# Hybrid convolution, attention and expert kernel: dispatch and routing placed in the expert stage, values one block later, results scaled on two engines

## The chip, the cores and the metric

The kernel is one program on one core of a Trainium2 chip. The metric is the time of one execution on the device in microseconds (us), and the time before is the median of three runs. The engines are PE (TensorE, matmuls), DVE (VectorE), ACT (ScalarE), POOL (GpSimd) and SP (SyncE, which here only issues DMAs). Each engine runs its own instructions strictly in the order in which they were written, and waits on semaphores for the others.

## What is computed

Sixteen images of 192 channels on a 32 x 32 grid (1024 tokens) pass one block of a network:

```python
x = x + conv_block(group_norm(x))            # scans over rows and columns, gate by tanh, mixed per token
t = x.reshape(B, C, H * W).transpose(0, 2, 1)
t = t + window_attention(layer_norm(t))      # 6 heads of 32, window 33, one class token
t = t + experts(layer_norm(t))
# experts(x):
scores = x @ gate_w + gate_b                 # 4 experts
probs = softmax(scores)
mask = sum(one_hot(top_k(probs, 2)))
masked = probs * mask / (sum(probs * mask) + 1e-9)
h = gelu(x @ w1[e] + b1[e])                  # 192 -> 768
y = h @ w2[e] + b2[e]                        # 768 -> 192
out = sum(masked[e] * y[e])
```

## The kernel before

The program is unrolled over the images. An image has two stages. In `attention(i)` PE, DVE and ACT walk through 11 query blocks (`NB`) of 93 queries. Block b has two halves of three heads, n = 2b and 2b+1, each with `scores(n)` (PE, L1490 and the mask L1493), the row maximum (DVE, L1064), three exponentials (ACT, L803), `turn(n)` (PE transposes, L1502), `copy_turned(n)` (DVE, L1046), and `values(n)` (PE, L1512); `normalize(b)` (DVE, L1053) closes the block. PE runs one block ahead: in step b it issues the scores of b and then the turns and values of b-1. The turned probabilities go through two PSUM banks (2 and 3) into the two halves of the tile `PT`, and the result of `values` goes to a corner of bank 2.

Attention ends with a tail: `turn_output` (L1551), `output` (L1561), `project_states(i+1)` (L1327, the convolution's first projection for the next image), `turn_tokens(i, 1)` (L1569) and `router(i, 1)` (L1577) for the second half of the tokens, with `token_rows` and `route` on DVE and `turned_tokens` (L786) on ACT.

In `experts(i, ...)` PE works through blocks of 512 dispatched tokens, all of one expert. Image 0 has no expert blocks, image 1 has one, images 2 to 15 have four each, and ten more (`experts(B)`) follow the last image. A block is six chunks of 128 hidden units, numbered n through the stage. A chunk is `ffn1` (PE, five matmuls, L1448), `gelu` (ACT, L774), `split` into a high and a low half (DVE, L1009 and L1012) and `ffn2` (PE, twelve matmuls, L1466 to L1468, and the bias L1464). `ffn2(n-1)` stands behind `ffn1(n)`. After a block's last `ffn2`, `block_out` multiplies two PSUM banks by the gates into the tile `Y` (DVE, L1036), and POOL adds `Y` to the output in memory with four indirect DMAs (`add`, L679).

Between the chunks each engine steps through two generators. `rest(i)` is the other half of the attention's end (`turn_output`, `output`, `turn_tokens(i, 0)`, `router(i, 0)`), and `conv(i+1)` is the next image's convolution: `scan`, `h1T` (L1365), four mixes of two token tiles (PE L1379 to L1391, tanh on ACT L745, DVE L980 and L981, statistics L986), the turn of the normalised tokens (L1402) and the 18 pieces of `project` (L1425 and L1434). A mix after the first waits for `mixed`, which DVE gives behind L981. Every `yield` ends a step, and a table says how many steps stand on each side of the chunk's `ffn2`:

```python
STEPS = [(1, n % 2) if n < 17 else (2, 1) for n in range(NSEL * HK)] + [(1, 1)]
```

so where a step stands among the chunks is set by the number of `yield`s (and `empty(n)`) ahead of it. Every engine has its own generators.

The dispatch of image i runs inside `attention(i)` for the tokens that `experts(i)` will take (those of image i-1): `route_exp` (ACT, the softmax's exponential, L790) ahead of the first block, `gates` (DVE, L1145 to L1162) behind block 0, `prefix` (PE, L1475, L1477) in block 2, `positions` and `schedule` (DVE, L1168 to L1210) behind block 2. `positions` gives `slots_ready`, at which POOL writes the tokens to their slots in memory (`scatter`, L664, 16 indirect DMAs). When these have landed and the schedule is ready, SP reads the slot rows and loads the experts' weights (`WB`, 1600 KB each) and the turned tokens. Attention also carries the group norm of the next image on DVE (`norm_channels` at b = 1, `norm_spread` and `norm_variance` at b = 3), which waits for that image's load `XR`, issued by ACT at the start of attention.

After image 15 there is no attention. `route_exp(B)`, `gates(B)`, `prefix(B)`, `positions(B)`, `schedule(B)` and `scatter(B)` stand between `experts(15)` and `experts(16)`.

Of the kernel before, what the change touches and what calls it, by code (L numbers as in the profile page):

```python
# [16 lines left out]
NT = T // 128  # L17
# [25 lines left out]
LINKS_0, LINKS_1, LINKS = 72, 67, 73  # L43
# [15 lines left out]
    wo_done=NP, x2_ready=NP, ln2_eps=2, ln2_rstd=2, xn2_ready=2, xn2T_done=2, xnT_ready=2,  # L59
# [5 lines left out]
BLOCK = dict(ffn1_done=HK, gelu_done=HK, hh_ready=HK, hl_ready=HK, ffn2_chunk=HK, y_ready=1, added=16 * 4)  # L65
# [8 lines left out]
def hybrid_kernel(nc, x, proj_w, y_wa, y_wb, y_scale, eye, gavg, cavg, norm_w, norm_b, g1_wT, g1_b, g2_wT, bias_row,  # L74
# [3 lines left out]
    with ctx:  # L78
# [108 lines left out]
        PICK = sb("PICK", [128, NSEL_END, E])  # L187
# [3 lines left out]
        SCHED = sb("SCHED", [128, NSEL_END, 2], I32)  # L191
# [4 lines left out]
        HF = sb("HF", [128, 2, NH])  # L196
        HHI = sb("HHI", [128, 2, NH], F16)
# [195 lines left out]
        dve_link, w_chosen, moves_begun, ends_cleared = sem("dve_link"), sem("w_chosen"), sem("moves_begun"), sem("ends_cleared")  # L393
# [44 lines left out]

        def empty(n):

            for _ in range(n):
                yield
# [15 lines left out]
        STEPS_AHEAD = 2  # L458
        STEPS = [(1, n % 2) if n < 17 else (2, 1) for n in range(NSEL * HK)] + [(1, 1)]
# [92 lines left out]
        def _(sp):  # L552
# [16 lines left out]
            def tokens(i, j):  # L569

                if j >= NSEL:
                    sp.wait_ge(f["ffn1_done"], upto("ffn1_done", i, j - XRING, HK))
                    sp.wait_ge(f["added"], upto("added", i, j - XRING, 16 * 4))
                row = sp.value_load(SCHED[0:1, j, 0:1], min_val=0, max_val=E * CAP - BS)
# [6 lines left out]
            def expert(i, j):  # L581

                if j >= 2:
                    sp.wait_ge(f["ffn2_chunk"], upto("ffn2_chunk", i, j - 2, HK))
                sp.sem_inc(w_chosen, 1)
                row = sp.value_load(SCHED[0:1, j, 1:2], min_val=0, max_val=(E - 1) * 128)
# [45 lines left out]
        def _(pool):  # L632
# [8 lines left out]
            def conv_states(i):  # L641
                rstd(i, GTR[:], GTV[:], NT, "mixln_eps", "mixln_rstd")
                pool.wait_ge(s["hs_rows_moved"], at("hs_rows_moved", i, 16 * KP))
                if not first(i):
                    pool.wait_ge(s["xn2T_done"], at("xn2T_done", i, 0))
                pool.tensor_tensor(PSPARE, PSPARE, PSPARE, ALU.mult)
# [9 lines left out]
            def scatter(i):  # L656

                if not second(i):
                    pool.wait_ge(f["added"], upto("added", i, 0))
                pool.wait_ge(s["slots_ready"], at("slots_ready", i, 0))  # L660
                pool.sem_inc(moves_begun, 1)
# [7 lines left out]
            def add(i, j, last_blocks=False):  # L669
# [5 lines left out]
                pool.wait_ge(f["y_ready"], upto("y_ready", i, j, 1))  # L675
                pool.sem_inc(moves_begun, 1)
# [6 lines left out]
            def image(i):  # L683
                if not first(i):
                    scatter(i)
# [22 lines left out]
            scatter(B)  # L708
# [5 lines left out]
        def _(act):  # L714
# [11 lines left out]
            def conv(i):  # L726
                yield from empty(5)
# [4 lines left out]
                yield from empty(2)  # L732
# [43 lines left out]

            def store(i, half):
# [14 lines left out]
            def attention(i):  # L792
                if not last(i):
                    load(i + 1)
                if not first(i):
                    route_exp(i)
# [16 lines left out]
                turned_tokens(i, 1)  # L813
                store(i, 1)

            def rest(i):

                yield from empty(2)
# [7 lines left out]
                yield  # L826

            def experts(i, *side):
                step(side, STEPS_AHEAD)
                for n in range(blocks_of(i) * HK):  # L830
                    gelu(i, *divmod(n, HK))
                    step(side, sum(STEPS[n % len(STEPS)]))
                finish(side)
# [33 lines left out]
            route_exp(B)  # L867
# [7 lines left out]
        def _(dve):  # L875
# [68 lines left out]
            def conv(i):  # L944
# [12 lines left out]
                yield from empty(2)  # L957
# [12 lines left out]
                yield  # L970
                dve.wait_ge(s["mixln_rstd"], at("mixln_rstd", i, 1))
# [4 lines left out]
                yield from empty(4)  # L976
# [38 lines left out]
            def block_gates(i, j):  # L1015
# [3 lines left out]
                                       PICK[:, j, :].unsqueeze(1).broadcast_to((128, 4, E)), ALU.mult))  # L1019
                link(dve.tensor_reduce(YG[:, wslot(i, j), :], YP[:], AX.X, ALU.add))  # L1020
# [9 lines left out]
            def block_out(i, j):  # L1030

                dve.wait_ge(f["ffn2_chunk"], upto("ffn2_chunk", i, j, HK))
                if j >= 2:
                    dve.wait_ge(f["added"], upto("added", i, j - 2, 16 * 4))
                ws = wslot(i, j)
                dve.tensor_tensor(Y[:, ws, :, :].rearrange("p (a b) c -> p a b c", a=2),  # L1036
                                  PSUM[:, 6:8, 0:2 * C].rearrange("p a (b c) -> p a b c", b=2),
                                  YG[:, ws, :].rearrange("p (a b) -> p a b", a=2).unsqueeze(3).broadcast_to(
                                      (128, 2, 2, C)), ALU.mult).then_inc(f["y_ready"], 1)

            def attention(i):
                before, following = not first(i), not last(i)

                def copy_turned(n):
                    dve.wait_ge(s["pT_done"], at("pT_done", i, n + 1))
                    dve.tensor_copy(PT[:, n % 2, :, :], PSUM[0:KS, 2 + n % 2, 0:HH * QS].rearrange(  # L1046
                        "p (h q) -> p h q", h=HH)).then_inc(s["pT_copied"], 1)

                def normalize(b):
# [4 lines left out]
                                      PSUM[0:QS, 2, O_COL:O_COL + C].rearrange("p (h d) -> p h d", h=HEADS),  # L1054
# [3 lines left out]
                for b in range(NB + 1):  # L1058
                    if following and b == 3:
                        norm_spread(i + 1)  # L1060
                    if b < NB:
# [5 lines left out]
                    if following and b == 3:  # L1067
                        norm_variance(i + 1)
                    if b >= 1:
                        copy_turned(2 * b - 2)  # L1070
                        copy_turned(2 * b - 1)
                        normalize(b - 1)
# [660 lines left out]
```

## Time and profile before

| | us |
|---|---|
| median of three runs | 3483.03 (3482.77 to 3483.20) |
| the profiled execution | 3482.49 |
| its span | 3480.60 |
| PE, DVE, ACT, POOL busy | 2801.8, 1884.1, 1060.6, 813.3 |
| one image in the steady part (2 to 13), attention to attention | 198.0 |
| of these: first score to last score, tail, expert stage | 49.7, 23.1, 125.1 |
| from the last chunk of image 15 to the first chunk of the last ten blocks | 48 |

### The profile page before, as it was taken

The numbers are of one execution on the slowest core, as the hardware profiler recorded it, in microseconds if no ns is written. First come the engines' busy times: TensorE is split into PE (matmuls) and PEld (weight loads), VectorE is DVE, ScalarE is ACT, GpSimd is POOL, SyncE is SP. The second block draws the span as 40 slices with busy tenths as digits, with TensorE's granted clock in tenths as the row PEclk, the third lists the DMA queues.
The fourth block names the chain that finished last, engine by engine and source line by source line (L and its number), as shares of the span: only waits on it lengthen the run. The fifth ranks groups of instructions, "written<-read, shape, count | busy, mean of one in ns | idle before, by whom it ended". The sixth has DMA issues, their size and how long they took to land.

```text
span 3480.6 us, 49214 instructions
## 1 busy us (share of the span) xinstructions
PE 2801.8 (80%) x17571; PEld 2029.4 (58%) x17571; DVE 1884.1 (54%) x5214; ACT 1060.6 (30%) x3287; POOL 813.3 (23%) x656
## 2 busy tenths in 40 slices
PE   0586878888888788888988888888978888888587
PEld 0455555656566565656656665656656565666354
DVE  4553545555565556556464655555465655555354
ACT  0141414242333324233333324233332424233122
POOL 0000111131222223131222223122222313122424
PEclk9686878898989899898989899898989989898799
DMA  3320103123232323223232322323232312223465
GB/s 42 102 75 13 52 18 85 50 47 95 42 88 53 94 56 80 51 52 83 58 86 58 91 59 51 81 44 88 52 95 55 90 45 54 87 41 88 104 159 113
DMA packets 272627, 241.71 MB, mean 69 GB/s; under 512 B 209020, under 2 KB 250494, under 8 KB 261760
## 3 DMA queue, kind: packets, MB, share of 16 engines
q1 hardware_dynamic: 211648, 147.17, 15.5%
q0 software_dynamic: 50880, 52.59, 9.3%
q10 hardware_dynamic: 9856, 38.80, 3.5%
q8 instruction: 141, 2.31, 0.3%
q14 instruction: 102, 0.84, 0.1%
HBM read 133.29 MB, written 73.59 MB: 59 GB/s over the span
## 4 chain that ended last, share of the span: by engine, by line
PE 55%; DVE 20%; issue 4%; ACT 3%; POOL 2%; DMA 0%; SPq 0%; DVEq 0%; POOLq 0%
PE PSUM L1448 10%; PE PSUM L1425 7%; PE PSUM L1512 6%; PE PSUM L1490 4%; PE PSUM L1466 3%; PE PSUM L1561 3%; DVE NMX L1064 3%; PE PSUM L1434 3%; PE PSUM L1467 3%; PE PSUM L1468 3%; PE PSUM L1388 2%; ACT HF L774 2%; PE PSUM L1551 2%; PE PSUM L1577 2%; DVE PSPT L1046 2%
## 5 line engine op out<-in xcount | busy, mean ns | idle before, releaser
L1448 PE MATMUL PSUM<-XT,WB 128*128 128x512 f16 x2010 | 533.7, 399 | 44.5 <-DMA META<-slots 44.5
L679 POOL DMA_INDIRECT out_dram<-Y,META x228 | 360.5, 1581 | 716.3 <-DVE Y L1036 503.2
L1009 DVE TENSOR_SCALAR HHI<-HF 128x512 f16<-128x512 f32 x402 | 173.9, 433 | 645.3 <-ACT HF L774 643.9
L803 ACT ACTIVATE PSPT<-PSUM,NMX 94x126 f32<-94x126 f32 x1056 | 366.9, 358 | 465.9 <-PE PSUM L1502 256.8
L774 ACT ACTIVATE HF<-PSUM,WB 128x512 f32<-128x512 f32 x402 | 276.1, 687 | 741.9 <-PE PSUM L1448 741.6
L1466 PE MATMUL PSUM<-WB,HHI 128*128 128x192 f16 x1608 | 409.3, 255 | 19.0 <-DVE HLO L1012 17.6
L1467 PE MATMUL PSUM<-WB,HHI 128*128 128x192 f16 x1608 | 407.7, 254 | 0.0
L1468 PE MATMUL PSUM<-WB,HLO 128*128 128x192 f16 x1608 | 407.1, 253 | 0.0
L635 POOL TENSOR_TENSOR TR<-TV,MHALF 128x4 f32<-128x4 f32 (+1 forms) x48 | 59.5, 1239 | 1248.9 <-DVE TV L887 1248.9
L1490 PE MATMUL PSUM<-KBD,QT 128*94 128x378 f32 x704 | 327.9, 551 | 18.8 <-ACT PSPT L803 17.2
L1512 PE MATMUL PSUM<-VW,PSPT 126*94 126x32 f32 x2112 | 237.9, 267 | 127.2 <-DVE PSPT L1046 125.9
L1448 PEld LDWEIGHTS PSUM<-XT,WB 128*128 128x128 f16 x2010 | 198.8, 104 | 216.1 <-DMA META<-slots 44.6
L664 POOL DMA_INDIRECT slots<-XROW,IDX x256 | 250.5, 978 | 275.6 <-issue 175.8
L1512 PEld LDWEIGHTS PSUM<-VW,PSPT 126*94 126x94 f32 x2112 | 218.4, 183 | 160.4 <-DVE PSPT L1046 159.8
L1012 DVE SCALAR_TENSOR_TENSOR HLO<-HF,HHI 128x512 f16<-128x512 f32 x402 | 278.3, 692 | 13.9
L1064 DVE TENSOR_REDUCE NMX<-PSUM 94x3 f32<-94x378 f32 x352 | 184.7, 542 | 93.0 <-PE PSUM L1493 92.9
L1466 PEld LDWEIGHTS PSUM<-WB,HHI 128*128 128x128 f16 x1608 | 164.8, 102 | 86.8 <-issue 54.1
L803 ACT ACTIVATION_READ_ACCUMULATOR PSPT<-PSUM,NMX 94x1 f32 x1056 | 209.5, 198 | 0.0
L1467 PEld LDWEIGHTS PSUM<-WB,HHI 128*128 128x128 f16 x1608 | 162.7, 101 | 28.6 <-issue 13.5
L1468 PEld LDWEIGHTS PSUM<-WB,HLO 128*128 128x128 f16 x1608 | 162.6, 101 | 0.9
L1053 DVE TENSOR_TENSOR XW<-PSUM,RDEN 94x192 f32<-94x192 f32 x176 | 62.3, 354 | 180.3 <-PE PSUM L1512 180.3
L1502 PEld LDWEIGHTS PSUM<-EYE,PSPT 94*126 94x126 f32 x1056 | 124.8, 162 | 57.9 <-issue 36.5
(265 smaller groups left out, 4639.1 us busy)
## 6 DMA issues: line engine op xcount, KB each, us to landing
WB<-weights SPq DMA_DIRECT2D x67, 1600.0 KB, 6.8
XR<-in_x ACTq DMA_DIRECT2D x16, 768.0 KB, 5.2
out_dram<-X ACTq DMA_DIRECT2D x32, 384.0 KB, 2.4
weights<-WB ACTq DMA_DIRECT2D x4, 1600.0 KB, 6.3
GUP<-TGU SPq DMA_DIRECT2D x256, 8.0 KB, 1.8
slots<-XROW,IDX POOLq DMA_INDIRECT x256, 2.4
out_dram<-Y,META POOLq DMA_INDIRECT x228, 3.6
HF<-in_w ACTq DMA_DIRECT2D x6, 384.0 KB, 4.7
```

The costliest lines, as they stand in the source:

```text
L664: pool.indirect_dma_start(slots[:, :].bitcast(I32), bass.IndirectOffsetOnAxis(IDX[:, k, t:t + 1], 0), XROW[:, t, :].bitcast(I32), None, bo ...
L679: pool.indirect_dma_start(out[:, :], bass.IndirectOffsetOnAxis(row, 0), Y[:, wslot(i, j), q, :], None, bounds_check=B * T + BS - 1, oob_is ...
L774: act.activation(HF[:, k % 2, :], PSUM[:, 4 + k % 2, :], ACT.Gelu, scale=1 / (X_UP * W_UP), bias=bias).then_inc(f["gelu_done"], 1)
L803: e = act.activation(PS[0:QS, n % 2, h, :], PSUM[0:QS, n % 2, h * KS:(h + 1) * KS], ACT.Exp, bias=NMX[:, b, n % 2, h:h + 1], accum_out=DEN ...
L1012: dve.scalar_tensor_tensor(HLO[:, k % 2, :], HF[:, k % 2, :], H_UP, HHI[:, k % 2, :], ALU.mult, ALU.subtract).then_inc(f["hl_ready"], 1)
L1064: dve.tensor_reduce(NMX[:, b, n % 2, :], PSUM[0:QS, n % 2, 0:HH * KS].rearrange("p (h k) -> p h k", h=HH), AX.X, ALU.max, negate=True).the ...
L1448: mm = pe.matmul(dst, WB[:, ws, w:w + 128], XT[:, xs, chunk, :], start=(n == 0), stop=(n == 4))
L1466: pe.matmul(dst, HHI[:, k % 2, tok], w2h, start=False, stop=False, skip_group_check=True)
L1467: pe.matmul(dst, HHI[:, k % 2, tok], w2l, start=False, stop=False, skip_group_check=True)
L1468: mm = pe.matmul(dst, HLO[:, k % 2, tok], w2h, start=False, stop=(k == HK - 1), skip_group_check=True)
L1490: pe.matmul(PSUM[0:QS, n % 2, 0:HH * KS], QT[:, oh, b, :], KBD[:, oh, b, :, :].rearrange("p h k -> p (h k)"), start=True, stop=False)
L1512: mm = pe.matmul(PSUM[0:QS, 2, O_COL + c:O_COL + c + HD], PT[:, n % 2, h, :], VW[:, b, c:c + HD], start=True, stop=True)
```

## The change

Six things are moved or altered.

1. `route_exp`, `gates`, `prefix`, `positions` and `schedule` for image i+1 leave attention and become steps of `rest(i)` in the expert stage before it; `scatter(i+1)` moves on POOL to between `add(i, 1)` and `add(i, 2)`. The schedule's tiles (`SCHED`, `PICK`) are doubled for that. The same holds for the last dispatch, which now stands in `experts(15)`.
2. The second half's `turn_tokens`, `router`, `token_rows`, `route`, `turned_tokens` and `store` leave the tail and become the first steps of `rest(i)`.
3. In attention PE issues `values` of block b-2 in step b, no longer of b-1. Turned probabilities go through four PSUM banks (2 to 5) into four tiles (`PT` and, in the space of `HF`, `PT2`), and the results of `values` alternate between banks 6 and 7.
4. `group_variance` and `norm_variance` move from block 3 to blocks 4 and 5.
5. `block_out` is shared: DVE scales bank 6 ahead of the next block's first `split`, ACT scales bank 7 with two instructions behind the next block's first `gelu`.
6. The `yield`s are counted anew. The scan, the mixes and the projections come later among the chunks: the four mixes stood at n = 7, 8, 9 and 11, and stand at n = 10 to 13; the two turns of the normalised tokens stood at n = 14 and 15, and stand at n = 16. `mix` 1 waits for `slots_ready`.

```diff
-        STEPS_AHEAD = 2
-        STEPS = [(1, n % 2) if n < 17 else (2, 1) for n in range(NSEL * HK)] + [(1, 1)]
+        STEPS = [(1, n % 2) if n < 8 else (1, 1) if n < 16 else (2, 1) for n in range(NSEL * HK)] + [(1, 1)]
...
             def image(i):
-                if not first(i):
-                    scatter(i)
...
                 if not last(i):
                     conv_tokens(i + 1)
+                if not first(i) and blocks_of(i) > 1:
+                    add(i, 1)
+                scatter(i + 1)
                 if not first(i):
-                    for j in range(1, blocks_of(i)):
+                    for j in range(2, blocks_of(i)):
                         add(i, j)
...
+            def block_out(i, j):
+
+                ws = wslot(i, j)
+                act.wait_ge(f["yg_ready"], upto("yg_ready", i, j, 1))
+                act.wait_ge(f["ffn2_chunk"], upto("ffn2_chunk", i, j, HK))
...
+                for q in (2, 3):
+                    y = act.activation(Y[:, ws, q, :], PSUM[:, 7, (q - 2) * C:(q - 1) * C], ACT.Identity,
+                                       scale=YG[:, ws, q:q + 1])
+                y.then_inc(f["y_ready"], 1)
...
             def attention(i):
                 if not last(i):
                     load(i + 1)
-                if not first(i):
-                    route_exp(i)
...
+                yield from empty(2)
+                route_exp(i + 1)
+                yield
...
-                    if before and b == 0:
-                        gates(i)
-                    if before and b == 2:
-                        positions(i)
-                        schedule(i)
...
                 norm_tokens(X2, range(4, 8)).then_inc(s["xn2_ready"], 1)
-                token_rows(i, 1)
-                route(i, 1)
...
                 route(i, 0)
                 yield
+                yield
+                yield from gates(i + 1)
+                yield
+                positions(i + 1)
+                yield
+                yield from schedule(i + 1, last_blocks=last(i))
+                yield
...
-                    if n > 1 and k == 1 and j:
+                    if k == 0 and j:
                         block_out(i, j - 1)
+                    split(i, j, k)
...
                     if tp == 1 and not first(i):
-                        pe.wait_ge(s["route_shift"], at("route_shift", i, 0))
+                        pe.wait_ge(s["slots_ready"], at("slots_ready", i, 0))
...
-                    if n >= 2:
-                        pe.wait_ge(s["pT_copied"], at("pT_copied", i, n - 1))
-                        pe.wait_ge(s["o_normed"], at("o_normed", i, n // 2))
+                    if n >= 4:
+                        pe.wait_ge(s["pT_copied"], at("pT_copied", i, n - 3))
...
-                    if b >= 1:
-                        values(2 * b - 2)
-                        values(2 * b - 1)
-                    if before and b == 2:
-                        prefix(i)
+                    if b >= 2:
+                        values(2 * b - 4)
+                        values(2 * b - 3)
...
                 if following:
                     project_states(i + 1)
-                turn_tokens(i, 1)
-                router(i, 1)
+                pe.wait_ge(s["x2_ready"], at("x2_ready", i, 2))
```

PE at the end of attention, from `project_states` to the first `ffn1`, of the kernel before:

```order
L1327 MATMUL PSUM<-XG,PROJ 128x512 [waits i_xg_ready]
L1327 MATMUL PSUM<-XG,PROJ 128x512 x3
L1569 MATMUL PSUM<-EYE,XN 96x128 [waits i_xn2_ready]
L1569 MATMUL PSUM<-EYE,XN 96x128 x7
L1577 MATMUL PSUM<-GATEW,PSPT 128x4 [waits i_xnT_ready]
L1577 MATMUL PSUM<-GATEW,PSPT 128x4 x7
L1448 MATMUL PSUM<-XT,WB 128x512 [waits b_gelu_done,w_block_loaded1,x_block_loaded1]
L1448 MATMUL PSUM<-XT,WB 128x512 x4
```

and of the changed kernel (L1351 is `project_states`, L1472 `ffn1`, L1595 `turn_tokens`, L1488 the first row of `ffn2`):

```order
L1351 MATMUL PSUM<-XG,PROJ 128x512 [waits i_xg_ready]
L1351 MATMUL PSUM<-XG,PROJ 128x512 x3
L1472 MATMUL PSUM<-XT,WB 128x512 [waits w_block_loaded1,b_gelu_done,x_block_loaded1,i_x2_ready]
L1472 MATMUL PSUM<-XT,WB 128x512 x4
L1472 MATMUL PSUM<-XT,WB 128x512 [waits b_gelu_done]
L1595 MATMUL PSUM<-EYE,XN 96x128 [waits i_xn2_ready]
L1595 MATMUL PSUM<-EYE,XN 96x128 x7
L1488 MATMUL PSUM<-WB,ONES3 128x384 [waits b_hl_ready,b_hh_ready,b_y_ready]
```

The two first chunks now stand ahead of the turn of the tokens, and the router (L1603 there) stands one chunk further on.

DVE around the first two mixes in the expert stage, of the kernel before (HHI and HLO are the two rows of `split`; EM and X1 are the mix's; L1018 and L1020 are the gates of a block, L1136 a row of `route`):

```order
L1134 TENSOR_TENSOR SC<-PSUM,GB 128x16 [waits i_route_done]
L1136 TENSOR_REDUCE SM<-SC 128x4 [waits dve_link]
L1138 TENSOR_TENSOR SC<-SC,SM 128x16 [waits dve_link]
L980 SCALAR_TENSOR_TENSOR EM<-TM,PSUM 128x384 [waits i_mix_tanh]
L981 SCALAR_TENSOR_TENSOR X1<-EM,PSUM 128x384 [waits dve_link]
L1018 TENSOR_TENSOR YP<-META,PICK 128x16 [waits x_block_loaded2]
L1020 TENSOR_REDUCE YG<-YP 128x4 [waits dve_link]
L1009 TENSOR_SCALAR HHI<-HF 128x512 [waits b_ffn2_chunk,b_gelu_done,dve_link]
L1012 SCALAR_TENSOR_TENSOR HLO<-HF,HHI 128x512 [waits b_hh_ready]
```

and of the changed kernel, from the end of `positions` to the first mix's result and the half `block_out` of block 1 (L1201 to L1209 and L1213 to L1227 are `schedule`):

```order
L1192 SCALAR_TENSOR_TENSOR IDX<-SSUM,SMAX 128x8
L1028 TENSOR_SCALAR HHI<-HF 128x512 [waits b_ffn2_chunk,b_gelu_done]
L1031 SCALAR_TENSOR_TENSOR HLO<-HF,HHI 128x512 [waits b_hh_ready]
L1200 TENSOR_TENSOR PEND<-FILL,DONE 128x4 [waits i_slots_ready]
...
L1211 TENSOR_TENSOR PICK<-AFTERJ 128x16 [waits dve_link]
L999 SCALAR_TENSOR_TENSOR EM<-TM,PSUM 128x384 [waits i_mix_tanh,dve_link]
L1000 SCALAR_TENSOR_TENSOR X1<-EM,PSUM 128x384 [waits dve_link]
L1213 TENSOR_REDUCE FULL<-PICK 128x4
...
L1227 MEMSET SPARES 1x1 [waits dve_link]
...
L1058 TENSOR_TENSOR Y<-PSUM,YG 128x384 [waits b_added,b_ffn2_chunk,b_yg_ready]
```

The first mix's result stands behind `positions` and the first half of `schedule`, with a `split` between them.

## Rows read from the trace of the kernel before

**Rows 1.** Image 3 by stretch: busy PE, PEld, DVE, ACT, POOL; clock, DMA share, GB/s.

```profile
746.30:796.00 49.70, 38.46 (x242) 26.46 (x240) 34.59 (x114) 21.77 (x120) 22.57 (x21) 0.90 0.36 110
796.00:819.10 23.10, 18.67 (x100) 14.94 (x99) 11.48 (x38) 6.83 (x20) 1.01 (x1) 0.78 0.53 94
819.10:944.20 125.10, 111.15 (x741) 81.01 (x742) 65.18 (x161) 36.53 (x64) 25.94 (x18) 0.93 0.21 47
```

**Rows 2.** Timeline of PE, a plain query block: start, us, engine, line [idle before].

```profile
776.95 1.19 PE L1512 MATMUL PSUM<-VW,PSPT 126*94 126x32 f32 x12 [0.51 <-DVE PSPT L1046]
```

**Rows 3.** Timeline of ACT, first exponential of two plain blocks in a row.

```profile
776.29 0.36 ACT L803 ACTIVATE PSPT<-PSUM,NMX 94x126 f32<-94x126 f32 x1 [1.50 <-PE PSUM L1502]
...
780.12 0.36 ACT L803 ACTIVATE PSPT<-PSUM,NMX 94x126 f32<-94x126 f32 x1 [1.65 <-PE PSUM L1502]
```

**Rows 4.** Timeline of PE, image 7, blocks 1 to 3: two scores, one wait.

```profile
1540.96 0.88 PE L1490 MATMUL PSUM<-KBD,QT 128*94 128x378 f32 x2 [1.09 <-ACT PSPT L803]
...
1546.43 0.87 PE L1490 MATMUL PSUM<-KBD,QT 128*94 128x378 f32 x2
...
1557.13 0.33 PE L1320 MATMUL PSUM<-GD,GAVG 96*96 96x2 f32 x2 [2.86 <-DVE GD L921]
```

**Rows 5.** DVE's busy time in image 7: `gates`, then `positions` with `schedule`.

```profile
1540.38:1544.00 3.62, 3.22 (x16) 1.00 0.27 27
1552.61:1556.35 3.74, 3.24 (x25) 1.00 0.02 9
```

**Rows 6.** Timeline of PE, image 7, the tail's end and the first chunk.

```profile
1606.86 1.08 PE L1569 MATMUL PSUM<-EYE,XN 128*96 128x128 f32 x8 [0.86 <-DVE XN L899]
1609.05 1.95 PE L1577 MATMUL PSUM<-GATEW,PSPT 96*128 96x4 f32 x16 [1.11 <-ACT PSPT L786]
1610.86 1.24 PE L1448 MATMUL PSUM<-XT,WB 128*128 128x512 f16 x5
```

**Rows 7.** Waits of PE, image 7, tail and expert stage: total, times, longest.

```profile
PE PSUM L1365 <- ACT H L734: 4.3, 1, 4.3
```

**Rows 8.** Timeline of PE, image 7: a chunk, mixes 2 and 3, turn, projection.

```profile
1661.93 1.24 PE L1448 MATMUL PSUM<-XT,WB 128*128 128x512 f16 x5
...
1666.20 0.33 PE L1379 MATMUL PSUM<-ROWS,ONES 3*128 3x384 bf16 x1 [2.03 <-DVE X L981]
...
1667.15 1.49 PE L1388 MATMUL PSUM<-WY,XG 128*128 128x192 f32 x4
...
1676.68 0.81 PE L1388 MATMUL PSUM<-WY,XG 128*128 128x192 f32 x4
...
1687.14 1.05 PE L1402 MATMUL PSUM<-EYE,XN 128*96 128x128 f32 x8 [0.22 <-ACT XN L752]
...
1695.70 2.73 PE L1425 MATMUL PSUM<-XW,WQ 128*96 128x372 f32 x8 [0.43 <-DVE XW L472]
```

**Rows 9.** Timeline of DVE, image 7: `split` and mix ahead of PE's 1666.20.

```profile
1663.93 0.43 DVE L1009 TENSOR_SCALAR HHI<-HF 128x512 f16<-128x512 f32 x1 [3.10 <-ACT HF L774]
1664.40 0.69 DVE L1012 SCALAR_TENSOR_TENSOR HLO<-HF,HHI 128x512 f16<-128x512 f32 x1
1665.01 0.55 DVE L980 SCALAR_TENSOR_TENSOR EM<-TM,PSUM 128x384 f32<-128x384 f32 x1
1665.59 0.56 DVE L981 SCALAR_TENSOR_TENSOR X<-EM,PSUM 128x384 f32<-128x384 f32 x1
```

**Rows 10.** Groups by line: the table loads of `route_exp`: busy, mean ns, idle.

```profile
L790 ACT ACT_TABLE_LOAD x16 | 20.5, 1283 | 0.3
```

**Rows 11.** Timeline, last dispatch: POOL's first `scatter`, PE's first chunk.

```profile
3280.36 1.02 POOL L664 DMA_INDIRECT slots<-XROW,IDX  x1 [2.93 <-DMA out_dram<-Y,META]
...
3316.74 3.60 PE L1448 MATMUL PSUM<-XT,WB 128*128 128x512 f16 x8 [44.53 <-DMA META<-slots]
```

**Rows 12.** DMA issues, KB and us to landing: whole run, then 200 to 215 us.

```profile
XR<-in_x ACTq DMA_DIRECT2D x16, 768.0 KB, 5.2
...
XR<-in_x ACTq DMA_DIRECT2D x1, 768.0 KB, 8.9
```

More of the change, by code:

```diff
@@ L826, in rest @@
                 yield
+                yield from empty(2)
+                route_exp(i + 1)
+                yield
             def experts(i, *side):
-                step(side, STEPS_AHEAD)
                 for n in range(blocks_of(i) * HK):
-                    gelu(i, *divmod(n, HK))
+                    j, k = divmod(n, HK)
+                    gelu(i, j, k)
+                    if k == 0 and j:
+                        block_out(i, j - 1)
                     step(side, sum(STEPS[n % len(STEPS)]))
+                block_out(i, blocks_of(i) - 1)
                 finish(side)
@@ L956, in conv @@
                 yield
-                yield from empty(2)
+                yield from empty(4)
                 for tp in range(NP):
@@ L975, in conv @@
                 yield
-                yield from empty(4)
+                yield from empty(6)
                 for tp in range(NP):
@@ L1208, in schedule @@
                 rows = JVAL[:] if last_blocks else JROW[:, 0:n, :]
-                link(dve.tensor_tensor(SCHED[:, 0:n, :], PSEL[:, 0:n, 0:2], rows, ALU.add))
+                link(dve.tensor_tensor(SCHED[:, i % 2, 0:n, :], PSEL[:, 0:n, 0:2], rows, ALU.add))
                 dve.memset(SPARE, 0.0).then_inc(s["sched_ready"], 1)
             def rest(i):
-                yield from empty(2)
+                yield from empty(3)
+                route(i, 1)
+                yield
                 evacuate_oT(dve, 5, i)
@@ L1306, in _ @@
             experts(B - 1, rest(B - 1))
-            gates(B)
-            positions(B)
-            schedule(B, last_blocks=True)
             experts(B)
@@ L1359, in conv @@
                     yield
-                yield
+                yield from empty(4)
                 pe.wait_ge(s["h1_read"], at("h1_read", i, NP))
@@ L1481, in attention @@
             def attention(i):
-                before, following = not first(i), not last(i)
+                following = not last(i)
                 pe.wait_ge(s["piece_act"], at("piece_act", i, PIECES // 2))
@@ L1515, in values @@
                         mm.then_inc(s["pv_done"], 1)
-                for b in range(NB + 1):
+                for b in range(NB + 2):
                     if b < NB:
@@ L1581, in rest @@
             def rest(i):
+                yield
+                turn_tokens(i, 1)
                 yield from empty(2)
+                router(i, 1)
+                yield
                 if not last(i):
@@ L1611, in rest @@
                 yield
+                yield from empty(3)
+                prefix(i + 1)
+                yield
             def experts(i, *side):
-                step(side, STEPS_AHEAD)
                 chunks = blocks_of(i) * HK
@@ L1637, in _ @@
             experts(B - 1, rest(B - 1))
-            prefix(B)
             experts(B)
```

123 lines of the change are left out of this document (69 added, 54 removed).

## The prediction, as it was put on record

> **What bounds the kernel now.** I read the stretches of one steady image first, then the waits of PE in each, then the rows around the longest. An image takes 198 us: 49.7 from first to last score, 23.1 for the tail, 125.1 for the expert stage [rows 1]. PE is busy for 38.5, 18.7 and 111.2 of these, DVE for 34.6, 11.5 and 65.2, ACT and POOL for less. So in the expert stage PE is the bound but for 125.1 - 111.2 = 13.9 us of idle time in a few waits, the longest of them 4.3 [rows 7]. In attention no engine is full: the loop through three of them sets the time. In a plain block the first exponentials of two blocks in a row start 3.83 us apart [rows 3], and ACT waits 1.5 to 1.65 of that for PE. Eleven such blocks would take 42. In the image that I followed, eleven took 48.5, and the excess sits in blocks 0 to 4, which carry the dispatch and the next image's norm: block 1 takes 1546.43 - 1540.96 = 5.47, and block 3 has a wait of 2.86 [rows 4]. The 13 steady images (2 to 14) decide: 1 us in each is 0.37% of the whole.
>
> **Attention loses the dispatch.** `gates` takes 3.62 us of DVE and `positions` with `schedule` 3.74 [rows 5], at places where DVE's maxima feed ACT. Blocks 0 to 4 take 27.8 together, against 5 x 3.83 = 19.2 if they were plain: 8.6 too many, minus what the norm keeps. Image 0, which has no dispatch but the norm, takes 44.9 (by the starts of its scores, like 48.5 and 27.8) for eleven blocks, 3.6 less than 48.5, and there the load XR took 8.9 us instead of the usual 5.2, beside a 1600 KB weight transfer [rows 12]. In the changed kernel the second block's weights of the next stage are freed by the last `ffn2` of this one, so the same two transfers start together in every image; ACT issues XR behind its last half `block_out`, about 1 us later than now. If XR comes late, `norm_channels` holds DVE and one block takes 7.5; if not, 4.7. My sum over the blocks is 39.4 to 43, a gain of 5.5 to 9.1. I take **6.5**, near the late end because of that pair of transfers.
>
> **Values one block later** gains nothing of its own in my sum. PE's wait of 0.51 for the copied turn [rows 2] lies inside the 3.83 loop, which runs from the exponentials to the scores of the next block and the turn, and ACT waits either way. It only loosens the two last blocks, about 0.5, which is within the 6.5. Its cost: POOL's sums and the four buffers need no further time, and the first `values` waits for the last `Y`, which ACT finishes some 3 us before.
>
> **The tail.** From the end of `project_states` (1606.00) to the first chunk (1610.86) are 4.9 us [rows 6]. Of these 2.9 are PE's work on `turn_tokens` and `router`, which comes back in the expert stage, and 0.86 + 1.11 = **2.0** are waits, which go: DVE and ACT now do that work beside chunks.
>
> **The expert stage: which waits go.** The early ones go with their causes: the one of 4.3 for the gate's hidden units [rows 7], since H is now made two chunks ahead of `h1T` and not beside it, and the one for the scan's input, since PE comes there later. That of 2.03 for the mix [rows 8] and one of 2.25 for `Y` go too. I count 12.9 of the 13.9 as removed.
>
> **Which waits come.** DVE gets 3.62 + 3.74 of dispatch and about 2.5 of routing in a stage in which `split` stands between its steps, and in the changed order (shown with the change) mix 1 waits for all of it. In the steps below a chunk's `ffn1` and its `ffn2` are about 1.1 and 1.0 of PE at full speed [rows 8], a `split` 0.43 + 0.69 = 1.1, and a mix's two DVE steps 0.55 + 0.56 = 1.1 [rows 9]. As a test of this way of counting, today's wait ahead of mix 2, summed from the end of `ffn2` by these rows, gives 2.07; measured are 2.03 [rows 8].
> - Mix 1: behind `prefix` PE has only one `ffn2` (1.0), DVE has `positions` 1.2, a `split` 1.1, the first half of `schedule` 1.6 and the mix 1.1, in all 5.0. Wait: 4.0.
> - Mix 2: behind the `ffn2` that ends block 1 DVE has the half `block_out` 0.5, a `split` 1.1 and the mix 1.15. Wait: 2.8.
> - Mix 3: as mix 2 today, a little shorter, since a bias stands in the `ffn2`. Wait: 1.7.
> - First turn of the normalised tokens: today it comes 1687.14 - 1677.5 = 9.6 us behind mix 3 [rows 8], through DVE, POOL and ACT, and PE has other work nearly all the time. In the new order only five groups of chunks stand between, 5.2. With a gate step more on DVE, wait: 4.8.
> - First projection: 1695.70 - 1687.14 = 8.6 behind the first turn now [rows 8], and two chunks fewer lie between: 4.0, in two pieces.
>
> Together 17.3. Another 2.7 I leave for the first eight chunks, where DVE has 1.5 to 2 more per chunk than PE in two of them (zero if the order hides it, 5 if both are fully exposed). So 20.0 in place of 12.9: **+7.1**.
>
> **PE's speed.** Behind a wait the matmuls run slower for a while: the four of a mix take 1.49 after the wait of 2.03, and 0.81 in mix 3 [rows 8], which is the step between the clock's two levels (1.2 and 2.4 GHz). From such rows I estimate that slow matmuls cost 6.6 us of an image's expert stage now, behind three waits. The new waits stand one behind the other, four of them over 2.5. For mix 1, `ffn1` behind it and the two next mixes this lies on the path through DVE: 2.7 + 1.8 + 1.3, and 3.5 more around the turns and the first projection: 9.3. The difference is **+2.7**, with 0 (the clock recovers between them) and 7 (it stays low throughout) as ends. The Trainium skill, TensorE: Matmul & The Clock Gate, HAM oscillation, warns of just this, matmul bursts with idle gaps between them; the trace agrees in kind, by 1.49 against 0.81.
>
> **Two more table loads an image.** `route_exp` now stands between two `gelu`s, so the exponential's table is loaded and then the other one again. A load takes 1.28 [rows 10], with no more than 0.02 of idle time ahead. On ACT that is 2 x 1.28 + 0.23 = 2.8 in a stage where it is busy for 36.5 of 125.1 [rows 1]; the H1T copy behind it reaches mix 0 in time, and I cost it at nothing beyond the DVE sum, which begins behind it. If that cover is gone, 2.8. The Trainium skill, ScalarE: Activation LUTs, What ACT_TABLE_LOAD costs, gives 2.66 us a switch, as a drain comes with the load, and asks to group by table; by that figure, an estimate from the page, `gates` would start 1.4 later, 13 x 1.4 = 18 us more. The trace shows no drain.
>
> **`block_out` on two engines** takes 0.95 - 0.5 from DVE and from the bias's wait, already in the 2.25 above.
>
> **The end.** From the last chunk of image 15 to the first of the ten last blocks are 48.4 us, 44.53 of them an idle PE [rows 11]: exponential, gates, positions, 20.5 of `scatter` from 3280.36, the transposed load. In the changed kernel `gates` to `schedule` stand in chunks 9 to 11 of image 15, and `scatter` behind `add(15, 1)`: block 1's result comes about 52 us into the stage, 7.4 for the `add`, 20.5, and 14 for the load make 95, where now it is 119.4. The stage itself ends at about 80, so a gap of some 15 stays. That is -24.5; the tail gives -2 in waits, and -2.9 since its work falls into the gap; attention without the dispatch gives -7. Together **-36** (ends -20, if DVE's work lengthens the stage by 15 more, and -45). Images 0 and 1 have little PE work to cover DVE's new steps, and gain in attention of image 1: -3 (-10 to +6).
>
> **The sum.** A steady image: -6.5 - 2.0 + 7.1 + 2.7 = +1.3. Thirteen of them +17; images 0 and 1 -3; the end -36; in all -22 on the profiled 3482.49, and 0.5 between that execution and the median: 3461.
>
> **The rivals.**
> 1. *Waits and slow clock cost more than attention saves* (slower). One mechanism: DVE's run from `route` to mix 1 in chunks 8 to 11 leaves PE idle so that it stays at its low level until the projections. Price: the low-clock end, 7 rather than 2.7, with XR late (-5.5): +6.5 an image, 13 x 6.5 - 39 = +46, 3528. It decides from +3.5 an image on. For: the sum's two positive terms are larger than the negative ones; DVE's list is longest there. Against: slow matmuls are partly hidden in the next wait.
> 2. *DVE's list is absorbed* (faster by more). XR comes in time (-9), the early chunks cost nothing and the waits at the turns are as short as today's: -3.5 an image, 3483 - 45 - 39 = 3399. For: DVE is busy for 65 of 125 us.
> 3. *Break-even*: +2.5 to +3.5 an image against -39: 3476 to 3490.
> 4. *The end's gap stays*: SP's queue or POOL's `add(15, 1)` holds the scatter until the stage has ended; -36 becomes -5, so 3483 + 17 - 8 = 3492. Against: `slots_ready` comes 40 us before the stage's end.
>
> **How the numbers follow.** Forecast (-1 to +2.5 an image, 3430 to 3476) 0.38; rival 2, 0.18; rival 3, 0.12; rival 1, 0.24; rival 4, 0.08. A measurement of this kernel can tell about 0.2% (7 us) from no change. Faster: 0.56; same: 0.12; slower: 0.32. The range goes from rival 2's middle to rival 1's price, 3396 to 3530; the forecast's own is 3430 to 3476.
>
> **What would show it.** Right: first score to last score at 40 to 44, with the 2.86 wait gone; `ffn1` directly behind `project_states`; PE waits of about 4, 2.8 and 1.7 ahead of mixes 1 to 3 on DVE's X1, and one of about 5 at the turn; the expert stage of a steady image 138 (its 2.9 of added work included); a gap near 15 at the end. Wrong: `values` shortening the plain block below 3.7; mix 1 not waiting; the expert stage under 130, or over 142.

## The result, and the profile after

The changed kernel takes 3494.97 us (median of 30 runs, 3472.64 to 3516.53), the kernel before 3483.4 (30 runs of its own). The ratio is 1.0028, with a 95% interval of 1.0015 to 1.0042: slower by 0.28%. I had forecast 3461, faster. The time lies inside the range, and the sign is wrong.

The profiled execution, 3510.44 (span 3508.7), is a slow one of the 30: its span is 28 above that of the kernel before, where the medians differ by 11.6. By stage, from the starts of PE's instructions in the two traces:

| us | before | after | forecast |
|---|---|---|---|
| image 7: first to last score | 49.7 | 38.1 | 43.2 |
| image 7: tail | 23.0 | 16.8 | 18.2 |
| image 7: expert stage | 125.2 | 149.9 | 137.8 |
| image 7: all | 198.0 | 204.8 | 199.3 |
| images 2 to 14 together | 2577.4 | 2651.3 | 2594 |
| image 15 and the last ten blocks | 354.8 | 310.8 | 319 |
| images 0 and 1 | 343.7 | 334.4 | 341 |

So 13 images lose 74 us, and the end and the first two images give back 53. The remaining 7.4 lie ahead of image 0 (204.8 against 212.2); in the runs of the changed program below, the same stretch took 207 to 215, so nothing is read from it.

The three stretches of image 7, after (busy time of PE, PEld, DVE, ACT, POOL; clock, DMA share, GB/s), which answer to [rows 1]:

```profile
1562.90:1601.00 38.10, 33.98 (x221) 21.88 (x219) 27.78 (x74) 23.71 (x123) 6.88 (x5) 1.00 0.56 118
1601.00:1617.80 16.80, 14.86 (x87) 11.97 (x86) 9.17 (x35) 3.50 (x17) 1.01 (x1) 0.80 0.01 1
1617.80:1767.70 149.90, 127.65 (x774) 93.55 (x773) 72.27 (x205) 42.82 (x74) 41.97 (x34) 0.86 0.22 60
```

In the expert stage PE's idle time rose from 13.9 to 149.9 - 127.65 = 22.3, by 8.4; I had said 7.1. But PE's busy time rose by 16.5, from 111.2 to 127.7, and of that only 3.4 is moved work (`turn_tokens`, `router`, `prefix`). The other 13.1 is the same matmuls taking longer. The mean clock of the stretch says so too: 0.86, where it was 0.93.

PE's waits in that stretch (total, times, longest), which answer to [rows 7] and [rows 8]:

```profile
PE PSUM L1403 <- DVE X L1000: 8.0, 3, 3.9
PE PSUM L1426 <- ACT XN L753: 5.1, 2, 4.8
PE PSUM L1365 <- DVE X L1130: 2.9, 1, 2.9
PE PSUM L1449 <- DVE XW L476: 2.5, 1, 2.5
PE PSUM L1488 <- DVE HLO L1031: 1.4, 1, 1.4
PE PSUM L1587 <- DVE QT L1241: 1.2, 1, 1.2
```

The mixes (L1403), the turns (L1426) and the projection (L1449) wait much as summed: 3.9 at the first and 8.0 in all for three mixes (forecast 4.0 and 8.5), 4.8 at the turn (4.8), and 2.5 at the projection's first piece (4.0 in two pieces). The three other rows are in the first chunks, 5.5 together, where I had left 2.7. The longest of these, 2.9, is new: `conv`'s second transpose waits for L1130, DVE's `add_attention`, which reads the PSUM bank that the scan will write. It stands on DVE behind the chunk's `split`.

PE behind that wait (start, us, [idle before]):

```profile
1644.08 0.50 PE L1365 MATMUL PSUM<-EYE,XG 96*128 96x96 f32 x2 [2.89 <-DVE X L1130]
...
1646.26 6.16 PE L1379 MATMUL PSUM<-GUP,SCAN 128*128 128x128 f32 x28
...
1656.34 2.32 PE L1472 MATMUL PSUM<-XT,WB 128*128 128x512 f16 x5
```

The five matmuls of `ffn1` take 2.32, nearly twice the 1.24 of [rows 8], and the scan takes 6.16. The clock granted over the scan is 0.50, the lower of the two levels. The chunk with the wait lasts 16.4 us and the next one 6.2.

### The profile page after: what moved, and what is told of

It reads as the page before. It is cut to its first block, busy times and chain, and to the rows that moved or that the text cites. A ratio compares the mean times of both kernels' runs of the same rounds, so it can differ in the third digit from the quotient of the medians.

```text
span 3508.7 us, 49658 instructions
## 1 busy us (share of the span) xinstructions
PE 2877.7 (82%) x17571; PEld 2073.2 (59%) x17571; DVE 1852.0 (53%) x5214; ACT 1135.0 (32%) x3447; POOL 815.1 (23%) x656
## 3 DMA queue, kind: packets, MB, share of 16 engines
q8 instruction: 141, 2.31, 0.3%
## 4 chain that ended last, share of the span: by engine, by line
PE 59%; DVE 17%; issue 10%; ACT 8%; DMA 1%; SPq 1%; POOL 1%; ACTq 0%; DVEq 0%; POOLq 0%
PE PSUM L1472 9%; PE PSUM L1449 8%; PE PSUM L1514 6%; ACT PSPT L814 4%; PE PSUM L1587 3%; PE PSUM L1490 3%; PE PSUM L1458 3%; PE PSUM L1492 3%; PE PSUM L1491 3%; DVE HLO L1031 3%; PE PSUM L1379 3%; PE PSUM L1412 2%; DVE HHI L1028 2%; ACT HF L775 2%; PE PSUM L1537 2%
## 5 line engine op out<-in xcount | busy, mean ns | idle before, releaser
L1472 PE MATMUL PSUM<-XT,WB 128*128 128x512 f16 x2010 | 545.5, 407 | 15.9 <-DMA META<-slots 15.3
L1490 PE MATMUL PSUM<-WB,HHI 128*128 128x192 f16 x1608 | 418.2, 260 | 15.2 <-DVE HLO L1031 12.3
L1492 PE MATMUL PSUM<-WB,HLO 128*128 128x192 f16 x1608 | 417.1, 259 | 0.0
L1491 PE MATMUL PSUM<-WB,HHI 128*128 128x192 f16 x1608 | 416.7, 259 | 0.0
L1514 PE MATMUL PSUM<-KBD,QT 128*94 128x378 f32 x704 | 309.9, 522 | 67.8 <-ACT PSPT L814 58.3
L1472 PEld LDWEIGHTS PSUM<-XT,WB 128*128 128x128 f16 x2010 | 206.7, 105 | 223.5 <-issue 75.4
L1490 PEld LDWEIGHTS PSUM<-WB,HHI 128*128 128x128 f16 x1608 | 171.8, 107 | 91.7 <-issue 76.0
L1514 PEld LDWEIGHTS PSUM<-KBD,QT 128*94 128x94 f32 x704 | 88.0, 162 | 176.8 <-ACT PSPT L814 170.2
L1491 PEld LDWEIGHTS PSUM<-WB,HHI 128*128 128x128 f16 x1608 | 165.9, 103 | 23.6 <-issue 13.0
L1449 PE MATMUL PSUM<-XW,WQ 128*96 128x372 f32 (+1 forms) x384 | 142.2, 501 | 40.3 <-DVE XW L476 40.3
L1058 DVE TENSOR_TENSOR Y<-PSUM,YG 128x384 f32<-128x384 f32 x67 | 37.4, 558 | 235.1 <-issue 154.4
L1449 PE MATMUL PSUM<-XW,WK 128*96 128x504 f32 (+1 forms) x384 | 160.9, 553 | 0.0
```

The lines of the kernel that those rows point to most:

```text
L1449: mm = pe.matmul(PSUM[0:HC, n % 4, 0:width], W[:, j, oh * HC:(oh + 1) * HC], XW[:, j, b0:b1, keys], start=(j == 0), stop=(j == 1))
L1472: mm = pe.matmul(dst, WB[:, ws, w:w + 128], XT[:, xs, chunk, :], start=(n == 0), stop=(n == 4))
L1490: pe.matmul(dst, HHI[:, k % 2, tok], w2h, start=False, stop=False, skip_group_check=True)
L1491: pe.matmul(dst, HHI[:, k % 2, tok], w2l, start=False, stop=False, skip_group_check=True)
L1492: mm = pe.matmul(dst, HLO[:, k % 2, tok], w2h, start=False, stop=(k == HK - 1), skip_group_check=True)
L1514: pe.matmul(PSUM[0:QS, n % 2, 0:HH * KS], QT[:, oh, b, :], KBD[:, oh, b, :, :].rearrange("p h k -> p (h k)"), start=True, stop=False)
```

## The experiments

Theory A: the expert stage lost its time to PE's low clock behind new waits, above all behind that one of 2.9. Rival B: a wait costs its own length, and the rest is contention or something else on PE.

**e1: the bank freed one chunk earlier.**

```diff
                 token_rows(i, 1)
                 yield
-                yield
                 dve.wait_ge(s["x2a_free"], at("x2a_free", i, 1))
                 for tp in (0, 1):
                     add_attention(i, tp)
                 yield
+                yield
```

> One yield on DVE moved: the attention's result is added (and frees the PSUM bank that the scan needs) one chunk earlier; all else as in the changed kernel. Theory A (PE's low clock behind new waits is what the expert stage lost): the 2.89 us wait of PE ahead of the second conv transpose goes, and with it the slow scan: chunk 5 from 16.4 to about 10, chunk 6 from 6.2 to 3.2, expert stage from 149.9 to 138-141, total about 3495 - 13 x 9 = 3380. Rival B (a wait costs only its own length): expert stage 147, total about 3457.

3374.57 us (3373.1 to 3376.33), ratio 0.968 (0.9644 to 0.9717). The stage of image 7, in the columns of [rows 1]:

```profile
1564.40:1704.20 139.80, 119.32 (x775) 86.35 (x774) 72.96 (x205) 42.83 (x74) 41.98 (x34) 0.91 0.24 64
```

PE at the same transpose and the scan:

```profile
1587.62 0.33 PE L1365 MATMUL PSUM<-EYE,XG 96*128 96x96 f32 x2
...
1588.78 3.29 PE L1379 MATMUL PSUM<-GUP,SCAN 128*128 128x128 f32 x28
```

The wait is gone, and the scan takes 3.29. The stage is 10.1 shorter, though the wait was 2.9: PE's busy time fell by 8.3. In the mean of the 13 images it is 9.0 shorter, 139.4 in place of 148.3. One line's place in DVE's order was worth 120 us.

**e3: the wait filled, not removed.** The filler's writes fall into a PSUM bank in which `ffn2` accumulates, so part of the experts' sums is lost; all other work is done.

```diff
+                for _ in range(20):
+                    pe.transpose(PSUM[:, 6, 2 * C:2 * C + 128], EYE[:], EYE[:])
                 pe.wait_ge(s["x2_ready"], at("x2_ready", i, 4))
```

> The changed kernel with 20 transposes of a constant (about 2.6 us, result not used) ahead of PE's wait for the scan's PSUM bank. The wait's end does not move. Theory A (the clock): PE stays at its high level, the scan takes about 3.1 us and not 6.2, chunk 6 takes 3.2 and not 6.2, expert stage 6 to 9 us shorter in all 13 images, total 3380 to 3420. Rival B: scan and chunk 6 as they were, total 3495 or a little more.

3432.31 us (2 runs), ratio 0.9847 (0.9797 to 0.9897); a little above the forecast. The filler, what is left of the wait, and the scan:

```profile
1612.79 2.35 PE L1633 MATMUL PSUM<-EYE 128*128 128x128 f32 x20
...
1615.85 0.39 PE L1365 MATMUL PSUM<-EYE,XG 96*128 96x96 f32 x2 [0.71 <-DVE X L1130]
...
1617.05 3.29 PE L1379 MATMUL PSUM<-GUP,SCAN 128*128 128x128 f32 x28
```

The stretch of the scan in the columns of [rows 1], of the changed kernel and then of e3; the third number from the end is the clock:

```profile
1646.26:1652.23 5.97, 5.97 (x29) 5.97 (x30) 2.34 (x13) 0.00 (x0) 1.01 (x1) 0.50 0.00 0
```

```profile
1617.05:1620.30 3.25, 3.25 (x32) 3.25 (x32) 2.34 (x13) 0.00 (x0) 0.55 (x1) 1.00 0.00 0
```

PE reaches the scan as late as before: 3.06 lie between the filler's start and the transpose, as 2.89 did. Only what PE did in that time differs, and the scan takes 3.29 and not 6.16. The stage is 139.4 in this image and 143.0 to 143.2 in most; in the mean of the 13 images it goes from 148.3 to 143.2. So 5.2 of the 9.0 that e1 won come back with the wait still there, by PE's speed alone, and the rest, 3.8, is near the wait's own 2.9; by the medians, filling gives 63 us of e1's 120. Rival B, by which filling changes nothing, is out; a wait costs its own length and the slow matmuls behind it.

**e2: values undelayed.** The values of a block stand right behind its turns again; the four buffers and two result banks stay.

```diff
-                    if b >= 2:
-                        values(2 * b - 4)
-                        values(2 * b - 3)
+                    if b >= 1:
+                        values(2 * b - 2)
+                        values(2 * b - 1)
```

> The changed kernel with the values of a block issued right behind its own turns again, four turned buffers and the two result banks kept. If the delay itself shortened the plain block: 3.83 us again instead of 3.60, attention 38.1 to about 40.5, 13 x 2.4 = 31 us slower in all. If the four buffers did it, or the dispatch that left: 3.60 stays and attention is 38 to 38.5.

One execution, 3629.73 us, above all 30 of the changed kernel. The plain block is 3.83 again, and attention of image 7 is 45.3, not 38.1: more than I expected. Of the 7.2, 4.5 lie in blocks 1 to 4, 0.7 in the three plain blocks 5 to 7, and 2.0 in the last three. PE in two plain blocks, e2 and then the changed kernel:

```profile
1649.67 1.19 PE L1537 MATMUL PSUM<-VW,HF 126*94 126x32 f32 x12 [0.51 <-DVE HF L1067]
1650.69 0.85 PE L1514 MATMUL PSUM<-KBD,QT 128*94 128x378 f32 x2
...
1651.54 0.80 PE L1514 MATMUL PSUM<-KBD,QT 128*94 128x378 f32 x2
```

```profile
1587.32 1.11 PE L1537 MATMUL PSUM<-VW,PSPT 126*94 126x32 f32 x12
1588.53 0.88 PE L1514 MATMUL PSUM<-KBD,QT 128*94 128x378 f32 x2
...
1589.56 0.87 PE L1514 MATMUL PSUM<-KBD,QT 128*94 128x378 f32 x2
```

In e2 the values wait 0.51 for the copy, and the first scores stand behind them, so the second scores begin when PE comes to them. Without that wait PE has both ready as the exponentials end, and ACT waits 1.43 a block for PE instead of the 1.65 of [rows 3]:

```profile
1590.93 0.36 ACT L814 ACTIVATE PSPT<-PSUM,NMX 94x126 f32<-94x126 f32 x1 [1.43 <-PE PSUM L1525]
```

The larger part, in blocks 1 to 4, goes the same way, with more in it. In e2 the values of block 1 wait 2.31 for a copy of DVE, which also has the next image's norm there, and the scores behind them run slow (1.54 in place of 0.87):

```profile
1632.39 1.19 PE L1537 MATMUL PSUM<-VW,HF 126*94 126x32 f32 x12 [2.31 <-DVE HF L1067]
...
1633.59 1.54 PE L1514 MATMUL PSUM<-KBD,QT 128*94 128x378 f32 x2
```

**e5: attention's part alone**, on the kernel before. `prefix` uses columns of bank 2 there, and PE waits for `slots_ready` ahead of block 3's first turn.

```diff
+                    if before and b == 3:
+                        pe.wait_ge(s["slots_ready"], at("slots_ready", i, 0))
...
-                    if b >= 1:
-                        values(2 * b - 2)
-                        values(2 * b - 1)
+                    if b >= 2:
+                        values(2 * b - 4)
+                        values(2 * b - 3)
```

> The kernel before with attention's part of the change alone: values one block later, four turned buffers, two result banks, the group variance in blocks 4 and 5. Dispatch stays in attention (prefix writes to bank 2, PE waits for slots_ready ahead of block 3's turn), tail and expert stage as before. Theory: the delay is worth what e2 showed, 7.5 us an image, wherever the dispatch stands: attention 49.7 to 42, total 3483 - 14 x 7.5 = 3378. Rival: with the dispatch on DVE in blocks 0 to 3 the delay helps only the plain blocks, 6 x 0.23 and about 1 at the end: 3447.

3411.92 us, ratio 0.9793 (0.9777 to 0.9809): between the two. The stretches of image 7:

```profile
1505.40:1552.90 47.50, 42.80 (x230) 28.45 (x229) 34.33 (x112) 21.71 (x120) 22.59 (x21) 0.78 0.39 118
1552.90:1574.90 22.00, 18.09 (x112) 14.67 (x111) 11.65 (x40) 6.83 (x20) 1.01 (x1) 0.84 0.51 94
1574.90:1700.00 125.10, 111.22 (x742) 81.02 (x742) 65.19 (x161) 36.50 (x64) 25.89 (x18) 0.93 0.21 47
```

Attention goes from 49.7 to 47.5 here (45 to 46 in images 2, 3, 5 and 6, with a longer tail; nearly all of these images take 194.6 as a whole, 3.4 less than before), and to 45.3 by taking the dispatch out (e2), but to 38.1 by both. The two parts help each other: with the dispatch on DVE, blocks 1 to 4 take 4.8, 5.8, 6.9 and 6.3 here and 3.6, 4.1, 3.6 and 3.6 in the changed kernel, at a clock of 0.78 in this stretch against 1.00. PE waits 2.25 in block 1 for exponentials, whose maxima stand on DVE behind `gates`, and then runs slow:

```profile
1513.04 0.88 PE L1496 MATMUL PSUM<-KBD,QT 128*94 128x378 f32 x2 [2.25 <-ACT PSPT L808]
...
1518.84 1.55 PE L1496 MATMUL PSUM<-KBD,QT 128*94 128x378 f32 x2
```

The added wait for `slots_ready` isn't the reason: PE has no idle time at it. The expert stage is as before to 0.1 us. This part alone is thus better than the whole change, which spends its gain in the expert stage.

**e4: no table load for the routing's exponential.** The edit turns `ACT.Exp` in `route_exp` into `ACT.Identity`, so the gates have other values.

> Leaves out the exponential of the routing softmax: route_exp copies the scores, so no table is loaded there (two loads of 1.28 us an image less on ACT, and the routing gates differ). My step in the prediction: nothing changes, since prefix and PE's own work come later than the gates; the wait ahead of mix 1 stays 3.9, expert stage 149.9. Rival (the loads are on the path): mix 1's wait 1.3 to 2.8 shorter and the stage with it, 20 to 35 us in all. Which blocks the routing gives may differ a little.

One execution, 3502.7 us, within the spread of the changed kernel. The waits ahead of the mixes and turns in image 7:

```profile
PE PSUM L1403 <- DVE X L1000: 8.0, 3, 3.9
PE PSUM L1426 <- ACT XN L753: 5.3, 2, 4.8
```

They are the same to 0.2, with 34 table loads in the whole run in place of 62. The loads cost nothing at these waits, as DVE waits for `prefix` and not for them; one execution can't show a cost below the spread of the total. The warning of the Trainium skill, ScalarE: Activation LUTs, What ACT_TABLE_LOAD costs, does not bite in this place: each load takes 1283 ns as it says, but no drain shows in the trace (in image 7 of the changed kernel the load starts at 1673.30 and the exponential at 1674.59), and the work is covered.

**e6: results scaled by DVE alone**, on e1.

```diff
-                dve.tensor_tensor(Y[:, ws, 0:2, :], PSUM[:, 6, 0:2 * C].rearrange("p (b c) -> p b c", b=2),
-                                  YG[:, ws, 0:2].unsqueeze(2).broadcast_to((128, 2, C)), ALU.mult
-                                  ).then_inc(f["y_ready"], 1)
+                dve.tensor_tensor(Y[:, ws, :, :].rearrange("p (a b) c -> p a b c", a=2),
+                                  PSUM[:, 6:8, 0:2 * C].rearrange("p a (b c) -> p a b c", b=2),
+                                  YG[:, ws, :].rearrange("p (a b) -> p a b", a=2).unsqueeze(3).broadcast_to(
+                                      (128, 2, 2, C)), ALU.mult).then_inc(f["y_ready"], 2)
```

> e1 with the results scaled by DVE alone again (one instruction of 0.95 us for both banks ahead of the next block's first split, none on ACT). My step said that the sharing is worth about 0.45 a block where PE waits for it: 3374 plus 10 to 30. Rival: another wait hides it or ACT's two instructions cost as much, 3374 within 5.

3394.06 us, ratio 0.9731 (0.9709 to 0.9753), 20 above e1. In the profiled executions 6.4 of the difference are in image 15 and the last ten blocks (314.8 against 308.4), where nothing covers the longer step. A steady image takes 194.5 in most images, as in e1 (194.4 to 194.7), and 3.3 to 3.7 more in three (8, 9 and 11), about 10 in all, whose stage falls into a slower pattern of the clock:

```profile
1569.10:1708.80 139.70, 119.56 (x774) 87.35 (x773) 73.72 (x205) 42.24 (x69) 42.07 (x34) 0.91 0.25 68
...
1763.50:1907.00 143.50, 122.76 (x773) 88.88 (x772) 73.60 (x205) 42.24 (x69) 41.80 (x34) 0.89 0.25 66
```

So by these two executions the sharing pays at the end, and in a steady image not by its own 0.4 a block; 7.7 more lie ahead of image 0, which the edit doesn't touch. Why some images fall into the other pattern is not settled, and with it how much of the 20 is the edit's.

**e7: schedule behind the mixes**, on e1: DVE's `schedule`, whole, in chunk 15.

```diff
                 positions(i + 1)
                 yield
-                yield from schedule(i + 1, last_blocks=last(i))
+                yield from empty(8)
+                schedule(i + 1, last_blocks=last(i))
                 yield
```

> e1 with schedule, whole, in chunk 15 on DVE and not in chunk 11 ahead of the first mix's result. Theory A: PE's wait ahead of mix 1 falls from 3.9 by schedule's first half, to 2.3, chunk 11 from 11.5 to 9 or 10 and less slow time behind it; 2 to 4 us in 13 images: 3320 to 3350. Rival: the wait is PE's own lateness and prefix, mix 1 waits 3.5 to 4 still, 3374.

3330.18 us, ratio 0.9566 (0.9549 to 0.9583). The stage of image 7 is 136.2, and the mixes' waits are 1.5 shorter in all; the one ahead of mix 1 fell from 3.9 to 2.4, chunk 11 from 11.5 to 9.0:

```profile
PE PSUM L1403 <- DVE X L1000: 6.5, 3, 2.8
PE PSUM L1426 <- ACT XN L753: 5.1, 2, 4.8
```

```profile
1543.30:1679.50 136.20, 117.57 (x774) 85.41 (x773) 72.37 (x205) 42.86 (x74) 42.23 (x34) 0.92 0.24 66
```

```profile
1599.18 0.33 PE L1403 MATMUL PSUM<-ROWS,ONES 3*128 3x384 bf16 x1 [2.42 <-DVE X L1000]
```

**e8: the turns one chunk later**, on e7, in chunk 17, and the projection's pieces from chunk 19 on.

```diff
-        STEPS = [(1, n % 2) if n < 8 else (1, 1) if n < 16 else (2, 1) for n in range(NSEL * HK)] + [(1, 1)]
+        STEPS = [(1, n % 2) if n < 8 else (1, 1) if n < 19 else (2, 2) for n in range(NSEL * HK)] + [(1, 1)]
...
                     yield from empty(2)
-                yield from empty(3)
+                yield from empty(5)
```

> e7 with the turns of the normalised tokens one chunk later (17, one on each side of its ffn2) and the pieces of the projection from chunk 19 on, four a chunk. Theory A: the waits of 5.1 ahead of the turns and 2.5 ahead of the first piece fall to 3 and 0 to 1, with 1 to 3 us of slow matmuls: 4 to 7 us an image below e7. Rival: four pieces a chunk wait for their evacuation, the sum stays within 2 us of e7's.

3267.13 us, ratio 0.9382 (0.9364 to 0.94). Image 7's stage, and the waits that the edit was for:

```profile
1519.00:1647.30 128.30, 111.97 (x775) 80.93 (x774) 72.69 (x205) 42.72 (x74) 41.83 (x34) 0.97 0.26 70
```

```profile
PE PSUM L1490 <- DVE HLO L1031: 2.7, 3, 1.8
PE PSUM L1449 <- DVE XW L476: 2.5, 1, 2.5
...
PE PSUM L1426 <- ACT XN L753: 0.8, 1, 0.8
```

The wait at the turns fell from 5.1 to 0.8, while 2.5 ahead of the first piece stayed and 2.1 came ahead of `ffn2` (L1490, 0.6 in e7). Idle time fell by 2.3 (18.6 to 16.3), and busy time by 5.6: as in e1, more than twice as much in speed as in waiting. This kernel does all that the changed one does and is 6.2% faster than the kernel before.

## Why the prediction was wrong

The time's place in the range is luck: attention came out 5.1 better and the expert stage 12.1 worse than summed, and two of my own signs of being wrong came true, a plain block of 3.60 (under 3.7) and a stage of 149.9 (over 142).

- **Attention.** Gain 11.6 where I took 6.5, and the upper end was 9.1. The step that failed is "values one block later gains nothing of its own": I placed PE's wait of 0.51 [rows 2] inside the loop because ACT waits either way, and did not ask what stands behind the waiting values on PE. It is the next block's scores, which the loop needs. e2 puts the delay at 7.2 with the dispatch gone; e5 at 2.2 with it in place. The term that I had priced, the dispatch, gave only 4.4 by itself (49.7 to 45.3 in e2), under its low end of 5.5: the gain came from the one at nothing. My 48.5 for "eleven" blocks is also the way from the first score of block 0 to that of block 10, ten steps; ten plain ones are 38.3, so the excess was 10.2 and not 6.5. The load XR held DVE up in two steady images of 13 (number 12 by 3.2, with a block of 7.38, and number 13 by 0.9) and not in each; its median over the run is 5.8, against 5.2 in [rows 12]:

```profile
XR<-in_x ACTq DMA_DIRECT2D x16, 768.0 KB, 5.8
```

- **Tail.** 6.2 shorter, forecast 4.9; right in kind. The 2.9 of work came back, as said.
- **The waits of the expert stage.** Right for the mixes and the turn, to 0.5; the projection's 4.0 came as 2.5. The step that was mis-sized is "another 2.7 I leave for the first eight chunks": 5.5 came. I had walked through DVE's list from `route` on, where I expected the trouble, and not through the chunks ahead of it, where a shared PSUM bank ties the scan to `add_attention`.
- **PE's speed: the term that decided.** +2.7 forecast, with 7 as its end; +13.1 measured. I had costed slow matmuls only behind the waits that I had found, and by the path through DVE. The largest piece came behind the wait that I had not found, on 28 scan matmuls and two chunks, with PE itself the bound. e1 and e3 show it: 10 in image 7, and 9 in the mean, from a wait of 2.9, with 8.3 of the 13.1 gone in e1. From the forecast's +1.3, take off the 5.1 of attention and the 1.3 of the tail that came beyond it, and add the 12.1 that the stage took too much: that is the +6.8 of image 7, to rounding (+5.7 in the mean of the 13).
- **The table loads**, costed at nothing: right as far as one execution shows (e4). **The two engines for `block_out`**: worth nothing that shows in a steady image of the same clock pattern, and 6.4 over the last 14 blocks in the profiled executions (e6).
- **The end.** -44 where -36 was forecast. The gap ahead of the ten last blocks is 15.3 in place of the 44.53 of [rows 11], as worked out:

```profile
3346.01 4.45 PE L1472 MATMUL PSUM<-XT,WB 128*128 128x512 f16 x10 [15.29 <-DMA META<-slots]
```

- **The rivals.** The first one came true in sign and mechanism, at a lower price than its 3528 (the better attention), and at another place: it named chunks 8 to 11, and the worst stretch was chunks 5 and 6. Rival 4's 3492 lies nearest by number, but the gap that it is about did not stay (15.3). Rival 1's place and the missing wait are what the prediction lacked; its chance of 0.24 was too low for a case whose two positive terms I had myself found larger than the negative ones.

## What to carry to other kernels

Where work is moved into a stage that PE bounds, walk through every engine's list from the first chunk of the stage on, and ask at each shared buffer who must have read it; a wait of 3 us on PE cost 9 to 10 here. Once the waits are known, move the instruction that ends each of them, one edit at a time: three such edits (e1, e7, e8) turned a change that lost 0.3% into one that gains 6.2%. And when a wait lies ahead of an instruction on an in-order engine, price what is queued behind it, not the waiting engine's idle time.

## What the runs showed of the hardware

PE's speed depended on what it did before, not on what it waited for: with 2.35 us of meaningless transposes in the wait, the scan took 3.29 us at a granted clock of 1.00, and behind an idle PE 6.16 at 0.50, the two levels of the clock (2.4 and 1.2 GHz). The Trainium skill, TensorE: Matmul & The Clock Gate, HAM oscillation, names idle gaps between bursts as what drops the clock; here the trace agrees in kind, with the wait of 2.89 above.

One program's time also spread with the clock. The same expert stage of the changed kernel took 143.1, 146.2 to 147.4 or 149.9 us within one execution, with nearly the same idle time (22.3 and 23.3 in images 7 and 3) and a busy PE of 127.65 and 123.23. The 30 runs lie between 3472.64 at a mean clock of 0.892 and 3516.53 at 0.880. With the one wait removed (e1) the four runs lie within 3.2 us of each other at 0.906; but e7 and e8, which lack it too, spread over 11 and 12 us, so the wait alone is not shown to be the cause.
